# Self-attention stage: q and k of the second head group are computed in the logits' banks, and the third weight matrix is split before the values are evicted

## What was changed

Two things are changed in the head of the plan. The split of the third weight matrix (`("W", 2)`, Wk) stands before the two values units instead of behind them; for ScalarE, which has no share in the values units, the order stays what it was, for VectorE the subtraction now comes before the two evictions into `V`. And q and k of group 1 become a unit of the new kind `N`: it is computed in `T`, which no logits use yet, has two semaphores of its own, `next_full` and `next_taken`, and no number in the turn of `M[0]` and `M[1]`. So all later `M` units change buffers, and the first maxima units of group 0 wait for the units two places ahead without q and k of group 1 between them. The first logits wait for `next_taken`.

```diff
-        plan = [("M", "xt", (0, 0)), ("M", "xt", (0, 1)), ("W", 0), ("W", 1), ("M", "v", (0, 0, 0)), ("M", "v", (0, 0, 1)),
-                ("W", 2), ("M", "qk", 0), ("W", 3), ("M", "qk", 1)]
+        plan = [("M", "xt", (0, 0)), ("M", "xt", (0, 1)), ("W", 0), ("W", 1), ("W", 2), ("M", "v", (0, 0, 0)), ("M", "v", (0, 0, 1)),
+                ("M", "qk", 0), ("W", 3), ("N", "qk", 1)]
...
+        next_full, next_taken = sem("next_full"), sem("next_taken")
...
-                queue.wait_ge(m_free, drained("qk", n))
+                if n == 1:
+                    queue.wait_ge(next_taken, 1)
+                else:
+                    queue.wait_ge(m_free, drained("qk", n))
...
-                elif x[0] == "M" and x[1] == "qk":
+                elif x[0] in ("M", "N") and x[1] == "qk":
                     n = x[2]
                     c = n % G
-                    src = M[at["qk", n] % 2]
+                    src = T if n == 1 else M[at["qk", n] % 2]
...
-                    act.wait_ge(m_full, at["qk", n] + 1)
+                    if n == 1:
+                        act.wait_ge(next_full, 1)
+                    else:
+                        act.wait_ge(m_full, at["qk", n] + 1)
...
-                elif x[0] == "M":
+                elif x[0] in ("M", "N"):
                     kind, arg = x[1:]
-                    n = at[kind, arg]
-                    m = M[n % 2]
+                    beside = x[0] == "N"
+                    n = None if beside else at[kind, arg]
+                    m = T if beside else M[n % 2]
...
-                    last.then_inc(m_free, 1)
+                    last.then_inc(next_taken if beside else m_free, 1)
...
-                if x[0] == "M":
+                if x[0] in ("M", "N"):
                     kind, arg = x[1:]
-                    n = at[kind, arg]
-                    m = M[n % 2]
-                    t.wait_ge(m_free, n + 1)
+                    beside = x[0] == "N"
+                    m = T if beside else M[at[kind, arg] % 2]
+                    if not beside:
+                        t.wait_ge(m_free, at[kind, arg] + 1)
...
-                    last.then_inc(m_full, 1)
+                    last.then_inc(next_full if beside else m_full, 1)
                 elif x[0] == "S":
...
+                    if n == 0 and s == 0:
+                        t.wait_ge(next_taken, 1)
```

## What the kernel has to compute

```python
q = split_heads(x @ Wq.T + bq); k = split_heads(x @ Wk.T + bk); v = split_heads(x @ Wv.T + bv)
scores = jnp.einsum('bhqd,bhkd->bhqk', q, k) * scale
scores = jnp.where(causal, scores, -jnp.inf)
attn = softmax(scores, axis=-1)
ctx = jnp.einsum('bhqk,bhkd->bhqd', attn, v)
x = _layernorm(x + ctx.transpose(0, 2, 1, 3).reshape(b, t, D) @ Wo.T + bo)
```

## Where the time went without the edit

| | |
|---|---|
| median of 3 runs | 2573.51 (2572.28 to 2574.54) |
| profiled execution, its own time | 2594.45 |
| its span | 2592.7 |
| mean granted TensorE clock | 0.878 |
| PE busy | 2025.5 (78%) |
| PEld busy | 1362.0 (53%) |
| DVE busy | 1739.4 (67%) |
| ACT busy | 1247.0 (48%) |
| POOL busy | 771.5 (30%) |

### Profiler output for the unedited kernel

The page is one execution under the profiler, slowest core; times in us unless marked ns, Lnnn a source line. Parts: engine busy times, 40 slices in busy tenths (PEclk is TensorE's granted clock), DMA queues, the critical chain, the costliest instruction groups (busy, mean ns, idle before and its releaser), DMA issues. The chain is left out here.

```text
span 2592.7 us, 33108 instructions
## 1 busy us (share of the span) xinstructions
PE 2025.5 (78%) x12220; PEld 1362.0 (53%) x12252; DVE 1739.4 (67%) x2695; ACT 1247.0 (48%) x2228; POOL 771.5 (30%) x872
## 2 busy tenths in 40 slices
PE   5999999377778787688887499999940479889990
PEld 4777787222222222355554378787830357667760
DVE  3546565376767675789997445556659855379986
ACT  2233232167555556367777423223229541178971
POOL 1111213201594950121110121122315204055525
PEclk8899999678888989899997689999975789889995
DMA  5332322456343420400000332223210030099966
GB/s 154 82 74 50 74 50 50 142 143 175 86 142 88 143 59 7 185 1 1 1 1 1 98 73 65 56 53 74 50 65 1 0 117 1 4 408 423 414 276 194
DMA packets 84591, 264.62 MB, mean 102 GB/s; under 512 B 17504, under 2 KB 19040, under 8 KB 73424
## 3 DMA queue, kind: packets, MB, share of 16 engines
q0 software_dynamic: 29632, 151.50, 17.5%
q1 hardware_dynamic: 53776, 110.75, 15.1%
q10 hardware_dynamic: 1024, 0.26, 0.0%
HBM read 169.87 MB, written 41.72 MB: 82 GB/s over the span
## 5 line engine op out<-in xcount | busy, mean ns | idle before, releaser
L921 DVE TENSOR_REDUCE x_negm<-x_M 128x2 f32<-128x1024 f32 x256 | 309.4, 1224 | 112.8 <-PE x_M L981 112.2
L870 ACT ACTIVATE x_PT<-x_T 128x512 f32<-128x512 f32 x512 | 279.9, 598 | 201.5 <-PE x_T L1001 196.3
L327 ACT ACTIVATE L_attn_PT<-L_attn_T 128x512 f32<-128x512 f32 x320 | 175.5, 595 | 359.0 <-PE L_attn_T L559 359.0
L409 DVE TENSOR_REDUCE L_attn_negm<-L_attn_M 128x2 f32<-128x1024 f32 (+1 forms) x192 | 192.1, 1041 | 57.2 <-PE L_attn_M L540 57.1
L234 POOL DMA_DIRECT2D L_attn_QKS<-L_attn_HL x64 | 34.8, 544 | 599.0 <-ACT L_attn_HL L312 565.1
L1001 PE MATMUL x_T<-x_QS,x_KS 49*128 49x512 f32 x512 | 141.1, 548 | 64.5 <-ACT x_PT L870 44.9
L557 PE MATMUL L_attn_T<-L_attn_QKS 97*128 97x256 f32 (+3 forms) x512 | 166.2, 386 | 8.4 <-DMA L_attn_QKS<-L_attn_mT 6.1
L1001 PEld LDWEIGHTS x_T<-x_QS,x_KS 49*128 49x128 f32 x512 | 52.1, 200 | 214.4 <-ACT x_PT L870 131.2
L1010 PE MATMUL x_O<-x_PT,x_V 128*32 128x512 f32 x1024 | 155.6, 684 | 8.3 <-issue 8.3
L538 PE MATMUL L_attn_M<-L_attn_QKS 96*128 96x384 f32 (+2 forms) x384 | 139.7, 434 | 28.1 <-DVE L_attn_XTL L383 11.5
L981 PE MATMUL x_M<-x_KS,x_QS 48*128 48x512 f32 x512 | 119.1, 463 | 42.1 <-DMA x_QS<-x_xl 23.4
(11 more groups left out here) (394 smaller groups left out, 5568.0 us busy)
## 6 DMA issues: line engine op xcount, KB each, us to landing
L_attn_QKS<-L_attn_HL SPq DMA_DIRECT2D x192, 128.0 KB, 4.7
L_attn_QKS<-L_attn_HL POOLq DMA_DIRECT2D x192, 128.0 KB, 3.9
moe_y_rows<-slots_YS SPq DMA_DIRECT2D x47, 256.0 KB
x_WRAW<-in_w_gateT POOLq DMA_DIRECT2D x8, 1024.0 KB, 7.5
x_QS<-x_xh SPq DMA_DIRECT2D x128, 64.0 KB, 2.4
x_WRAW<-in_w_upT POOLq DMA_DIRECT2D x8, 1024.0 KB, 5.2
x_WRAW<-in_w_downT POOLq DMA_DIRECT2D x8, 1024.0 KB, 6.3
ffn_w<-x_WTER POOLq DMA_DIRECT2D x12, 512.0 KB, 3.7
```

The source lines that it names most:

```text
L327: ac.activation(PT[:, s, bank], T[:, bank], ACT.Exp, scale=SCALE).then_inc(t_free, 1)
L409: last = ve.tensor_reduce(negm[:, g % 2, h0:h0 + nh, i], src, AX.X, ALU.max, negate=True)
L870: ac.activation(PT[:, s // 4, head(s), :], T[(STEPS_S * g + s) % 3][:], ACT.Exp, scale=SCALE).then_inc(t_free, 1)
L921: ve.tensor_reduce(negm[:, g % 2, u // 4:4:2, u % 4], m[:].rearrange("p (r k) -> p r k", r=2), AX.X, ALU.max, negate=True).then_inc(m_free, 1)
```

## Forecast, written ahead of the run

It took the self-attention heads as bound by TensorE's waits, where little runs side by side. 3.07 + about 1.4 us, twice, is 9 us, with 0 for the logits' banks: 2573.5 - 9 = 2564.5, said as 2565.0, range 2560.0 to 2569.5.

## Measured

The kernel needs nearly the same time, 0.46% less.

| | before | after |
|---|---|---|
| median, both timed side by side, 20 runs each | 2574.97 (2570.57 to 2581.70) | 2564.19 (2553.45 to 2572.28) |
| ratio, 95% interval | | 0.9954 (0.9942 to 0.9966) |
| profiled execution, its own time | 2594.45 | 2568.81 |
| its span | 2592.7 | 2567.0 |
| mean granted TensorE clock | 0.878 | 0.877 |

The kernel is faster by 0.46%, which is 0.0046 x 2575 = 11.8 us, between 8.8 and 14.9 by the interval. Busy times hardly move (PE 2025.5 to 2027.2, DVE 1739.4 to 1740.9).

The account below looks back on a forecast made before the run.

Parts of the forecast that it names:

- The wait goes whole, and no eviction is delayed: Head of both self-attentions: subtracting for Wk before the values' evictions removes TensorE's 3.07 us wait each time, delaying no eviction.
- The idle time is what lowers the clock behind it: Behind TensorE's wait for Wk: if the gap lowers the granted clock to 0.63 for 4.60 us, another 1.7 us goes.
- Its size, taken as 1.4 us for each self-attention: Slow matmuls behind the wait for Wk: about 1.4 of the possible 1.7 us counted as gain, in each self-attention.
- The clock in later groups: After the head: the clock falling into another pattern was a way to no gain, about 2573 us; within 0.2% had 0.15.
- The logits' banks bring nothing: First maxima units: the second is made inside the 3.98 us wait, the third still needs the first's reduction; counted 0.
- The head start reaches the end: Stages behind the head: no fixed-time waits seen, so all 9 us should arrive, unless the steady part's DMA wait takes it.

## Review

### Why the prediction was right, and where its sum was short

The prediction said 2565 us, 9 us less than before; measured were 2564.19 and a ratio of 0.9954, 11.8 us less (8.8 to 14.9). The move that it named makes the gain. That the number came so close owes something to chance, as one term was taken too small, a gain in later groups was not foreseen, and the two medians of the changed kernel lie 3.5 us apart (2564.19 and 2560.66).

The main cause of the gain is that VectorE's subtraction for the third weight matrix, 2.29 us long, no longer stands behind the two evictions of the values. TensorE needs its result for q and k of the first four heads (group 0). Before, ScalarE's high part of the matrix was ready at 20.64 us, VectorE began at 27.21, and TensorE stood idle 3.07 us in each of the two self-attentions with nothing else to do. After, VectorE subtracts at 20.26 and TensorE goes on without a gap. With this move alone the kernel took 2566.52 against 2575.11 us (ratio 0.9962, 0.9949 to 0.9975); with nothing changed but q and k of the second four heads (group 1) computed in the logits' banks it took 2578.94 (ratio 1.0012). Below, the opening of a self-attention is the time from its first values matmul to its first maxima matmul, and maxima units are the matmuls of the first pass over the logits, from which VectorE takes the row maxima.

- *The wait goes whole, and no eviction is delayed.* Right. Between the last values matmul and q and k of group 0 TensorE lost 3.23 us in the first self-attention before (26.41 to 29.64) and loses nothing after; the first eviction (22.82) waits for TensorE, not for the subtraction, which ends at 22.55. That is only 0.27 us of room in the first self-attention.
- *The idle time is what lowers the clock behind it.* Right, and shown: with 13 matmuls put into the wait, which stayed as long as it was, the granted clock stayed at 1.00, q and k of group 0 ran at 2.4 GHz throughout, the way from there to the maxima fell from 14.83 to 13.16 us, and the kernel took 2569.79 against 2575.11 us (ratio 0.9980, 0.9968 to 0.9992). The Trainium skill, page "TensorE: Matmul & The Clock Gate", Part 1, says of this gate that "the default state is throttled, and activity releases the throttle"; by that rule an engine that is kept busy keeps its clock, and the trace with the added matmuls agrees (1.00 against 0.88).
- *Its size, taken as 1.4 us for each self-attention.* This is the term that was mis-sized. The way from q and k of group 0 to the first maxima became 1.76 us shorter in the first (14.83 to 13.07) and 1.78 in the second (14.70 to 12.92). Before, the granted clock was 0.63 for 4.60 us behind the gap, which gave 0.37 x 4.60 = 1.7, and the prediction took off part of it for doubt about the cause, which belongs in the range and not into the sum. With the gap itself at 3.23 us from start to start, not 3.07, the two terms come to 5.0 us for each self-attention where 4.5 was counted. A further 0.6 and 0.4 us came from the values units themselves, where the clock rose earlier in the profile of after (8.39 to 7.81, 8.44 to 8.05); that moment differs from profile to profile and is not the change's doing: in the first self-attention the values took 7.8 to 8.1 us in the four profiles with the subtraction ahead and 7.3 to 8.4 in the four without. The openings of the two self-attentions together are 5.57 + 5.40 = 11.0 us shorter, and 5.25 + 4.90 = 10.2 us in a second profile of the same kernel. The first lies inside the 8.8 to 14.9 us measured with it; the second is less than the 11.8 to 18.5 us measured with that one.
- *The clock in later groups.* The prediction had it only as a way to lose the gain: that it falls into another pattern. It did so in the second self-attention, and the time fell. From the first values matmul to the last exponential that self-attention took 431.2 to 433.6 us in the four profiles with the subtraction ahead there and 439.6 to 441.2 in three without it and without added matmuls; measured from 439.6 that is 6.0 to 8.4 us less, where the opening gave 4.9 to 5.4. In one stretch of later groups, moving the subtraction alone made the same 179 matmuls take 24.52 us at a granted clock of 1.00 instead of 29.26 at 0.83. The forecast had no term for this; why the clock falls there in one kernel and not in the other stays open.
- *The logits' banks bring nothing.* The prediction said that the second of the first maxima units can be made inside its wait, but that the third starts no earlier. Right on the path: with or without the banks the third unit starts 6.6 to 6.8 us after the first, since it needs VectorE's reduction of the first, and VectorE comes to that only after q and k of group 1. The wait of about 4 us moved from the second unit to the third (4.80 us). Whether the banks cost or save a few microseconds elsewhere is open: alone they came out 3.1 us longer (0.5 to 5.7), on top of the split with a lower ratio (0.9941 against 0.9962, intervals overlapping), and no trace explains either.
- *The head start reaches the end.* Borne out for the second self-attention (ratio 0.9970, 0.9951 to 0.9988, with the subtraction moved there alone), narrowly for the first. In the single pair of traces the first one's looked lost: the first logits came 5.6 us earlier (62.18 to 56.54), but the second self-attention began its values only 0.7 us earlier (1458.31 and 1457.59). With the split moved in the first self-attention alone the kernel still took 2568.51 against 2575.70 us (ratio 0.9978, 0.9957 to 0.9998), and in the second alone 2568.86. So some of the first one's gain arrives, and the interval, 0.5 to 11.1 us, leaves open how much. The start of the second self-attention's values lay anywhere from 1450.2 to 1463.7 us in eight profiles: from the last exponential of the first self-attention to there it took 995.4 to 1009.2 us, more variation than the gain (995.5 to 1009.2 with the subtraction ahead in the first, 995.4 to 1005.6 without). Whether the stages between take a part back is not shown.

### What to carry to other kernels

Where one list of work orders every engine, look at each engine's share of it alone: an item that is ready early (here a subtraction whose input lay there for 6.6 us) but stands behind an item that waits for another engine makes a third engine idle, and moving one entry cures it. Price a TensorE gap as the gap plus the slow matmuls behind it, here 3.2 + 1.8 us, and expect that the clock of later groups can change with it, here for another 0.6 to 3.5 us in one of the two self-attentions; and before a buffer is added against a visible wait, follow what the unit after the next one needs, since the wait may only move there.

### What the runs showed of the hardware

- A gap of 3.07 us cost 1.6 to 1.8 us more in slow matmuls. Not all of them came at once: in the kernel before TensorE restarted at 29.64 at the fast rate and was slow from about 30.8 to 34.2; with q and k of group 1 in the logits' banks as the only change it was slow from its first matmul behind the same gap (0.77 and 0.63 us at 28.31 and after) and the stretch took about the same, 14.71 us against 14.83.
- The moment at which the clock rises under steady matmuls differs from execution to execution. The values units took 7.3 to 8.5 us for the same 48 matmuls in the two self-attentions of eight profiles. The same page of the Trainium skill, in Part 1, tells that the moment of the change is run-variable, and these profiles agree.
- The printed granted clock can miss a slow stretch. In before it reads 1.00 for the values units of the first self-attention, though 27 of the 48 matmuls are 0.21 us apart, which for 256 columns is 1.2 GHz; by an estimate from these distances it should be about 0.66. In after it reads 0.71, which fits: 21 of the 48 are 0.21 us apart.

```profile
18.02:26.41 8.39, 8.39 (x48) 8.34 (x48) 2.98 (x2) 1.91 (x1) 0.00 (x0) 1.00 0.36 126
```
```profile
17.68:25.49 7.81, 7.81 (x48) 7.81 (x49) 5.20 (x3) 1.91 (x1) 0.00 (x0) 0.71 0.46 135
```

  "TensorE: Matmul & The Clock Gate" in the Trainium skill, Part 1, Seeing it yourself, warns that the recorded clock events have been unreliable, and the row of before agrees; the distance between matmuls is the safer reading.
